# One block for dispatch and experts, and idle TensorE products between the first maxima, in a kernel of a state space layer, two soft mixtures of experts and a linear attention

## The diff under test

The experts' code moves into a class whose methods issue one step of each engine, and the dispatch's block runs these steps after its own loop. The experts use the dispatch's PSUM banks (`LB` for the hidden products, `MB` for the down products, `AG` for the slots). The tail of the last phase is put between the first expert steps of each engine. The first two pairs wait until the banks of the last four logits tiles have been read; the first four pairs wait for the slots of the first two phases, the others for all. Ahead of the first phase, TensorE now transposes all four groups first, and issues after each of the 16 maxima's products two products of 256 columns whose result nobody reads (four more after the turn); VectorE takes all reductions first and then the four subtractions (`tokens.low`).

```diff
+class Experts:
...
+    def __init__(self, nc, c, ctx, name, sT, eo, hidden_banks, down_banks, slot_banks):
...
+    def on_tensor(self, pe, j, slots_ready, banks_free, between):
...
+        if self.exists(j, 1):
+            slots_ready(pe, j + 1)
+            banks_free(pe, j + 1)
+            up(j + 1, 1 - pj, 0)
+            up(j + 1, 1 - pj, 1)
+        between()
+        if self.exists(j, -1):
+            to_slots(j - 1, 1 - pj)
+        if self.exists(j, 0):
+            down(j, pj, 0)
+            down(j, pj, 1)
...
+        experts = Experts(nc, c, ctx, f"{name}_exp", sT, eo, LB, MB, AG)
...
+            def keep_busy(times):
+
+                for _ in range(times):
+                    nc.tensor.matmul(AG[1][:, 0:2 * P], c.seh[:, 0:P], c.seh[:, 0:2 * P], start=True, stop=True)
+
...
             for g in range(tokens.HALF):
                 tokens.transpose(pe, g, LB[g])
-                if g:
-                    for k in range(CHUNKS):
-                        max_logit(0, CHUNKS * (g - 1) + k)
-            for k in range(CHUNKS):
-                max_logit(0, OPS - CHUNKS + k)
+            for k in range(OPS):
+                max_logit(0, k)
+                keep_busy(2)
             turn(0)
+            keep_busy(4)
...
-            total(NP - 1)
-            spread_inverse(NP - 1)
-            fold(NP - 1)
+            def slots_ready(pe, j):
+                if j % CHUNKS == 0:
+                    pe.wait_ge(slots_low, 2 if j < CHUNKS else NP)
+
+            def banks_free(pe, j):
+                if j < 2:
+                    for n in (STEPS - 4 + 2 * j, STEPS - 3 + 2 * j):
+                        wait_bank_read(pe, n)
+
+            def between(j):
+                def piece():
+                    if -1 <= j <= 1:
+                        (total, spread_inverse, fold)[j + 1](NP - 1)
+                    if j == 1:
+                        pe.wait_ge(slots_low, NP - 1)
+                    if j == 2:
+                        pe.wait_ge(slots_low, NP)
+                return piece
+
+            for j in range(-1, SB + 1):
+                experts.on_tensor(pe, j, slots_ready, banks_free, between(j))
...
+            for k in range(OPS):
+                peak(0, k)
             for g in range(tokens.HALF):
                 tokens.low(dve, g, LB[g])
-                if g:
-                    for k in range(CHUNKS):
-                        peak(0, CHUNKS * (g - 1) + k)
-            for k in range(CHUNKS):
-                peak(0, OPS - CHUNKS + k)
...
-            inverse(NP - 1)
-            weigh(NP - 1)
-            slots_lower(NP - 1)
+            for j in range(-1, SB + 1):
+                if -1 <= j <= 1:
+                    (inverse, weigh, slots_lower)[j + 1](NP - 1)
+                experts.on_vector(dve, j)
...
             keep(NP - 1)
-            slots_high(NP - 1)
+            for j in range(-1, SB + 1):
+                if j == 1:
+                    slots_high(NP - 1)
+                experts.on_scalar(act, j)
...
-            pool.wait_ge(tokens.xh_ready, tokens.NG)
...
             for j in range(-1, SB + 1):
-                body(j, j % 2)
...
+                experts.on_gpsimd(pool, j)
+            pool.wait_ge(experts.hid_lo, NE)
...
-            moe_dispatch(nc, c, f"{name}_disp", xh, xT, sT)
-        moe_experts(nc, c, f"{name}_exp", sT, eo)
+            moe_dispatch(nc, c, f"{name}_disp", xh, xT, sT, eo)
```

More of the change, by code:

```diff
@@ L410, in low, with sem, sb, exists @@
                                      ALU.subtract).then_inc(self.xT_ready, 1)
-def moe_dispatch(nc, c, name, xh, xT, sT):
+class Experts:
+    FB = FF // P
+    def __init__(self, nc, c, ctx, name, sT, eo, hidden_banks, down_banks, slot_banks):
+        def sem(what):
+            return nc.alloc_semaphore(f"{name}_{what}")
+        def sb(what, shape, dt=F32):
+            return ctx.enter_context(nc.sbuf_tensor(f"{name}_{what}", shape, dt))
+        FB = self.FB
+        self.nc, self.c, self.sT, self.eo = nc, c, sT, eo
+        self.gate, self.hid = sb("gate", [P, 2, 2, FB, P]), sb("hid", [P, 2, 2, FB, P])
+        self.hh, self.hl = sb("hh", [P, 2, 2, FB, P], F16), sb("hl", [P, 2, 2, FB, P], F16)
+        self.oT = sb("oT", [P, 2, BATCH, P])
+        self.HB = [[hidden_banks[2 * pj + e2].ap().rearrange("p (w k s) -> p w k s", w=2, k=FB) for e2 in range(2)]
+                   for pj in range(2)]
+        self.DB = [bank.ap()[:, 0:2 * P].rearrange("p (e s) -> p e s", e=2) for bank in down_banks]
+        self.OB = [bank.ap()[:, 0:2 * P].rearrange("p (b o) -> p b o", b=BATCH) for bank in slot_banks]
+        self.up_done, self.gate_ready, self.hid_ready, self.down_done = (
+            sem("up_done"), sem("gate_ready"), sem("hid_ready"), sem("down_done"))
+        self.hid_hi, self.hid_lo, self.biased, self.out_transposed = (
+            sem("hid_hi"), sem("hid_lo"), sem("biased"), sem("out_transposed"))
+        self.out_hi, self.out_lo = sem("out_hi"), sem("out_lo")
+    def exists(self, j, ahead):
+        return 0 <= j + ahead < SB
+    def on_tensor(self, pe, j, slots_ready, banks_free, between):
+        nc, c = self.nc, self.c
+        pj = j % 2
+        def weights(e, col):
+            return [w[:, e, col:col + P] for w in (c.ewh, c.ewl)]
+        def up(j, pj, e2):
+            e = 2 * j + e2
+            wait(pe, self.hid_ready, e - 3)
+            rows = [self.sT[:, j, half, :, e2 * SLOTS:(e2 + 1) * SLOTS] for half in range(2)]
+            for which in range(2):
+                for k in range(self.FB):
+                    last = split_product(nc, self.HB[pj][e2][:, which, k, :], weights(e, which * FF + k * P), rows)
+            last.then_inc(self.up_done, 1)
+        def down(j, pj, e2):
+            e = 2 * j + e2
+            pe.wait_ge(self.hid_lo, e + 1)
+            if e2 == 0:
+                wait(pe, self.biased, j - 1)
+            for k in range(self.FB):
+                last = split_product(nc, self.DB[pj][:, e2, :], weights(e, 2 * FF + k * P),
+                                     (self.hh[:, pj, e2, k, :], self.hl[:, pj, e2, k, :]), k == 0, k == self.FB - 1)
+            last.then_inc(self.down_done, 1)
+        def to_slots(j, pj):
+            pe.wait_ge(self.biased, j + 1)
+            wait(pe, self.out_lo, j - 1)
+            for b in range(BATCH):
+                last = nc.tensor.transpose(self.OB[pj][:, b, :], self.oT[:, pj, b, :], c.ident[:, :])
+            last.then_inc(self.out_transposed, 1)
+        if self.exists(j, 1):
[9 more added lines that the diff above has]
+            down(j, pj, 1)
+    def on_scalar(self, act, j):
+        nc, c, pj = self.nc, self.c, j % 2
+        def gelu(j, pj, e2):
+            e = 2 * j + e2
+            act.wait_ge(self.up_done, e + 1)
+            wait(act, self.hid_ready, e - 3)
+            for k in range(self.FB):
+                last = nc.scalar.activation(self.gate[:, pj, e2, k, :], self.HB[pj][e2][:, 0, k, :], ACT.Gelu,
+                                            bias=c.bgT[:, k, e:e + 1])
+            last.then_inc(self.gate_ready, 1)
+        def high(j, pj, e2):
+            e = 2 * j + e2
+            act.wait_ge(self.hid_ready, e + 1)
+            wait(act, self.down_done, e - 3)
+            nc.scalar.copy(self.hh[:, pj, e2, :, :], self.hid[:, pj, e2, :, :]).then_inc(self.hid_hi, 1)
+        def out_high(j, pj):
+            act.wait_ge(self.out_transposed, j + 1)
+            nc.scalar.copy(self.eo[:, :, j, 0, :], self.OB[pj][:, :, :]).then_inc(self.out_hi, 1)
+        if self.exists(j, 1):
+            gelu(j + 1, 1 - pj, 0)
+            gelu(j + 1, 1 - pj, 1)
+        if self.exists(j, -1):
+            out_high(j - 1, 1 - pj)
+        if self.exists(j, 1):
+            high(j + 1, 1 - pj, 0)
+            high(j + 1, 1 - pj, 1)
+    def on_gpsimd(self, pool, j):
+        def low(j, pj, e2):
+            e = 2 * j + e2
+            pool.wait_ge(self.hid_hi, e + 1)
+            wait(pool, self.down_done, e - 3)
+            self.nc.gpsimd.tensor_tensor(self.hl[:, pj, e2, :, :], self.hid[:, pj, e2, :, :], self.hh[:, pj, e2, :, :],
+                                         ALU.subtract).then_inc(self.hid_lo, 1)
+        if self.exists(j, 1):
+            low(j + 1, 1 - j % 2, 0)
+            low(j + 1, 1 - j % 2, 1)
+    def on_vector(self, dve, j):
+        nc, c, pj = self.nc, self.c, j % 2
+        def hidden(j, pj, e2):
+            e = 2 * j + e2
+            dve.wait_ge(self.gate_ready, e + 1)
+            wait(dve, self.hid_lo, e - 3)
+            for k in range(self.FB):
+                last = nc.vector.scalar_tensor_tensor(out=self.hid[:, pj, e2, k, :], in0=self.HB[pj][e2][:, 1, k, :],
+                                                      scalar=c.buT[:, k, e:e + 1], in1=self.gate[:, pj, e2, k, :],
+                                                      op0=ALU.add, op1=ALU.mult)
+            last.then_inc(self.hid_ready, 1)
+        def bias(j, pj):
+            dve.wait_ge(self.down_done, 2 * j + 2)
```

(43 more changed lines are left out.)

## The computation

```python
x = _layernorm(x, norm_g, norm_b)
se = _layernorm(slot_embeds, slot_g, slot_b) * scale          # 16 experts x 64 slots = 1024 slots
logits = jnp.einsum('bnd,esd->bnes', x, se)
dispatch = jax.nn.softmax(logits, axis=1)                     # over the 2048 tokens
combine = jax.nn.softmax(logits.reshape(B, N, -1), axis=-1)   # over the 1024 slots
slots = jnp.einsum('bnd,bnes->besd', x, dispatch)
gate = jax.nn.gelu(jnp.einsum('besd,edf->besf', slots, Wg) + bg[None, :, None, :], approximate=False)
up = jnp.einsum('besd,edf->besf', slots, Wu) + bu[None, :, None, :]
eout = jnp.einsum('besf,efo->beso', gate * up, Wd) + bd[None, :, None, :]
out = jnp.einsum('bns,bso->bno', combine, eout.reshape(B, -1, 128))
```

## The kernel as it stood

| what | value |
|---|---|
| median of three runs | 965.74 us (963.04 to 965.76) |
| the profiled execution's own time, and its span | 962.69 us, 960.6 us |
| TensorE busy | 844.6 us (88%) |
| VectorE, ScalarE, GpSimd busy | 677.1, 581.2, 423.6 us |
| one reduction of a maximum (L596), VectorE | 684 ns, x128 |
| one subtraction of 128x512 (L605), VectorE | 684 ns, x86 |
| distance of two products of 512 columns, at half and at full clock | 0.43 us (from 261.83 to 262.26), 0.22 us (from 268.94 to 269.16) |
| turn of the first maxima and row copy: from the last maximum to the first logits product | 2.6 us (from 258.01 to 260.60) |
| granted TensorE clock, mean | 0.95 of full |
| first mixture: dispatch, experts | from about 236 to 382 us, from 382 to about 403 us |

### Profiler output for the unedited kernel

One profiled execution on the slowest core, in us unless ns is written; L12 is line 12 of the kernel. 1 busy time (PEld: TensorE's weight loads), 2 busy tenths in 40 slices (PEclk: granted clock), 3 DMA queues, 4 the chain that ended last, 5 costly groups with the idle time before them and its releaser, 6 DMA issues. The chain is left out here.

```text
span 960.6 us, 18909 instructions
## 1 busy us (share of the span) xinstructions
PE 844.6 (88%) x5491; PEld 561.8 (58%) x5491; DVE 677.1 (70%) x1567; ACT 581.2 (61%) x1365; POOL 423.6 (44%) x388
## 2 busy tenths in 40 slices
PE   2659999995789998899997899996689998899998
PEld 1438777774244444767775466663234444867776
DVE  5747777766566652678887499998656653668886
ACT  3857676663357765767665555542357675766665
POOL 2148888885832221401111599895932221401111
PEclk9999999999599998999999799998599999999999
DMA  5011111110000000000000000000000000000000
GB/s 145 1 33 34 34 33 50 33 33 17 1 1 1 1 1 0 3 1 0 0 0 1 0 1 0 0 0 1 1 1 1 1 1 0 3 9 19 19 19 22
DMA packets 18795, 12.47 MB, mean 13 GB/s; under 512 B 3461, under 2 KB 18233, under 8 KB 18745
## 3 DMA queue, kind: packets, MB, share of 16 engines
q1 hardware_dynamic: 16040, 9.23, 3.4%
q0 software_dynamic: 544, 2.10, 0.7%
q10 hardware_dynamic: 2160, 0.53, 0.3%
HBM read 9.76 MB, written 2.10 MB: 12 GB/s over the span
## 5 line engine op out<-in xcount | busy, mean ns | idle before, releaser
L1010 POOL TENSOR_TENSOR x_res<-x_res,moe_comb_part 128x128 f32 (+1 forms) x64 | 29.2, 456 | 212.1 <-DVE x_res L993 212.1
L713 POOL TENSOR_TENSOR moe_disp_el<-moe_disp_e,moe_disp_eh 128x512 f16<-128x512 f32 x42 | 48.5, 1155 | 164.1 <-ACT moe_disp_e L669 164.1
L1030 ACT CAST moe_comb_eh<-moe_comb_T 128x512 f16<-128x512 f32 x128 | 68.7, 589 | 65.0 <-PE moe_comb_T L948 65.0
L596 DVE TENSOR_REDUCE moe_disp_mx<-moe_disp_M 128x1 f32<-128x512 f32 x128 | 83.7, 684 | 31.8 <-PE moe_disp_M L511 31.1
L971 DVE TENSOR_REDUCE moe_comb_nmx<-moe_comb_L 128x1 f32<-128x1024 f32 x64 | 78.3, 1224 | 32.4 <-PE moe_comb_L L938 32.4
L666 ACT ACTIVATE moe_disp_eh<-moe_disp_L 128x512 f16<-128x512 f32 x128 | 76.4, 597 | 28.7 <-PE moe_disp_L L501 28.0
L957 PE MATMUL moe_comb_O<-moe_eo,moe_comb_eh 128*128 128x256 f16 x512 | 91.2, 273 | 0.0
L959 PE MATMUL moe_comb_O<-moe_eo,moe_comb_el 128*128 128x128 f16 x512 | 87.8, 219 | 0.0
L605 DVE TENSOR_TENSOR moe_disp_el<-moe_disp_L,moe_disp_eh 128x512 f16<-128x512 f32 x86 | 58.5, 684 | 38.6 <-ACT moe_disp_L L672 38.6
L978 DVE TENSOR_TENSOR moe_comb_el<-moe_comb_T,moe_comb_eh 128x512 f16<-128x512 f32 x128 | 82.3, 685 | 3.6 <-ACT moe_comb_eh L1030 3.6
L1751 PE MATMUL att_CUM<-att_kv,upto 128*128 128x360 f32 (+1 forms) x192 | 79.6, 510 | 1.5 <-DVE att_w L1864 0.8
(11 more groups left out here) (322 smaller groups left out, 2378.3 us busy)
## 6 DMA issues: line engine op xcount, KB each, us to landing
x_res<-in_x_dram POOLq DMA_DIRECT2D x2, 1024.0 KB, 12.2
ssm_ew<-in_Wg SPq DMA_DIRECT2D x16, 128.0 KB, 2.0
ssm_ew<-in_Wu SPq DMA_DIRECT2D x16, 128.0 KB, 2.1
ssm_ew<-in_Wd SPq DMA_DIRECT2D x16, 128.0 KB, 2.2
out<-x_res SPq DMA_DIRECT2D x32, 64.0 KB, 1.6
se_nat<-in_slot_embeds ACTq DMA_DIRECT2D x1, 512.0 KB, 5.8
wp_nat<-in_in_proj_w SPq DMA_DIRECT2D x1, 384.0 KB
wout_nat<-in_out_proj_w SPq DMA_DIRECT2D x1, 128.0 KB
```

The source lines that it names most:

```text
L596: last = nc.vector.tensor_reduce(mx[:, j, c4:c4 + 1], MB[i % 2][:, :], AX.X, ALU.max).then_inc(maxed, 1)
L1030: nc.scalar.copy(eh[:, b, 4 * g:4 * g + 4, :], TB[g][:, :, :]).then_inc(hi_ready, 1)
```

## Measured

Faster: a run takes 2.5% less time than it did.

| kernel | median | ratio to before (95% interval) |
|---|---|---|
| before, beside the changed one | 964.39 us (962.53 to 965.76) | |
| changed | 940.1 us (938.6 to 942.1) | 0.9751 (0.9722 to 0.9779) |

The profiled execution of the changed kernel took 939.93 us, its span is 937.9 us. The kernel became 24.3 us faster by the medians, 22.7 us by the two spans.

The account below looks back on a forecast made before the run. The prediction took the dispatch's start to be bound by VectorE, with TensorE at half clock, and the border to hold a 7.4 us gap. It summed 2 x (4.5 + 5.5) = 20 us saved, giving 946 us, between 939 and 955.

Parts of the forecast that it names:

- 4.5 us per mixture stage at the start of the dispatch: Start of each dispatch: moved subtractions and a higher TensorE clock together save 4.5 us per stage.
- 5.5 us at the border: Between dispatch and experts: starting experts at once, with the tail between their steps, saves 5.5 us per stage.
- taking the four subtractions out from ahead of the last maximum: Dispatch start, VectorE: 2.7 us of subtractions then run beside the turn and row copy, saving about 2 us.
- The half clock in the first maxima: Dispatch start, TensorE: the clock rises only within the first maxima, which costs under 1 us.
- The second term: Dispatch start: 12 products ahead of the first transposition take 0.215 instead of 0.43 us each, 2.6 us less.
- The turn and the row copy: Dispatch start: they took 2.6 us from the end of the last maximum, with the subtractions to run beside them.
- the idle products to bring the clock up within the first maxima: Dispatch start: idle products fill TensorE at half clock, 0.85 us a maximum, so the clock rises.
- part of them fits into the pipeline's fill: Experts' start: the tail's 3 to 4 us stay on TensorE, but part fits into the pipeline's fill.
- the prediction's worst case: Clock stays half through the maxima, 13.6 us on TensorE; tail stalls ScalarE and VectorE for 7 us: 966 us.
- the half clock at the experts' start: Experts' start, TensorE: about 6 us at half speed should go too, worth 1 to 2 us.

## Looking back

### Why the kernel became faster, and how far the prediction was right

The prediction was 946 us (939 to 955), from 4.5 us per mixture stage at the start of the dispatch and 5.5 us at the border, the stretch from the last product of the dispatch to the first of the combine: 20 us in two stages. The kernel takes 940.1 us, 24.3 us less than before by the medians (ratio 0.9751, 0.9722 to 0.9779). **The main cause is that both mixture stages lost two stretches outside their steady part: 5.8 and 5.9 us at the start, where TensorE ran at half clock and VectorE did four subtractions ahead of the last maximum, and 5.4 and 5.6 us at the border, where the last phase's tail (total, spread, fold and the steps between them) ran alone.** The 105.74 us between them stayed as they were. With the new start alone in the two blocks of before, the kernel took 951.71 us; with the merged block alone, 952.66 us (before: 962.52 us). Each is about half of the gain.

**The start: right that order and clock both pay, too small in its size, and wrong in what raises the clock.** Of the 4.5 us forecast, about 2 were for taking the four subtractions out from ahead of the last maximum. The first logits product in fact came 2.9 and 3.1 us earlier, counted from the stage's first operation. The prediction left out that the old order also made VectorE wait twice for a transposition and its copy between the maxima, as these lines of the kernel before show:

```profile
247.56 0.69 DVE L409 TENSOR_TENSOR moe_xT<-moe_disp_L,moe_xT 128x512 f16<-128x512 f32 x1 [0.78 <-ACT moe_xT L405]
...
251.62 0.69 DVE L409 TENSOR_TENSOR moe_xT<-moe_disp_L,moe_xT 128x512 f16<-128x512 f32 x1 [0.78 <-ACT moe_xT L405]
```

These waits went with it, and the maxima were done 2.8 us earlier (21.36 us after the first stage's first operation before, 18.58 after). That is net of a cost that was left out too: with all 16 transpositions first, the first reduction began 8.21 instead of 7.68 us after that operation. The half clock in the first maxima was charged with up to 1 us. In the first stage the first three reductions began 0.86 us apart, against 0.62 on average later, so it cost about 0.5 us; in the second the clock rose under the first maximum. The second term, 2.6 us for twelve logits products at full instead of half clock, measured 2.9 and 2.8 us, since four transpositions behind them sped up too (0.60 instead of 1.04 us). The turn and the row copy had been put at 2.6 us from the end of the last maximum; these 2.6 us count from the turn's first product at 258.01, and from the end of the last maximum at 257.75 it is 2.9.

The prediction expected the idle products to bring the clock up within the first maxima. It came up there: the windows show 0.50 up to 247 us and 0.96 from 247 to 257. But without the idle products, and the order still new, it rose at about the same place, after 16 transpositions without a pause, and fell back to 0.50 at 251 us; the logits went out at half clock and the kernel took 944.85 us. So in this order the idle products held the clock and did not raise it. In the old order they did both: with them the clock was up from 250 us on, without them it was 0.50 from 243 to 266 us (first stage). The distances at the two levels, 0.43 and 0.22 us for 512 columns, are those at which TensorE runs at 1.2 and 2.4 GHz. The Trainium skill, TensorE: Matmul & The Clock Gate, in the section "Wait — 56ns, not 53.3ns?", gives 426.7 and 215.7 ns for them; this trace agrees.

Order and idle products are not a sum. With the old order and the idle products the kernel took 944.27 us, without either 952.66, with the new order alone 944.85, with both 940.1. By the profiles, the order counts for 1.7 and 1.2 us in the two stages beside the idle products and for 2.9 and 2.5 us without them: once the clock is up the turn takes 1.03 instead of 1.87 us, and the four subtractions, 2.5 us on VectorE, end last instead (TensorE waits 0.91 us for them).

**The border: right in its sum, with one term of it at the wrong place.** 5.5 us were forecast, 5.4 and 5.6 measured. The first expert product comes 0.22 us after the last of the dispatch instead of 7.74. Against that, the experts with the tail in them take 26.5 us instead of 24.5, although the tail's steps hold TensorE for 3.2 us (1.00 + 1.11 + 1.08): part of them fits into the pipeline's fill, as the prediction had said. With the tail run as a whole ahead of the experts in the one block, the kernel took 948.49 us, 8.4 us more, of which 4.0 and 4.3 us lie in the two borders. So the merge pays by the overlap. What is left against two blocks is 1.3 to 2.3 us per stage, and most of that is overlap as well: only 0.4 us pass between the end of the slots' last subtraction and the first expert product in the kernel before.

What the tail still costs shows on ScalarE. In its queue the copy of the folded slots stands ahead of the third pair's Gelu, and it waited 1.25 us for the fold, which TensorE issues behind the up products of that pair. The third Gelu began 4.35 us after the second, in both stages, against 2.14 us with the tail run first. From the first Gelu to the last it takes 18.06 us in the changed kernel and 16.08 us with the tail first; these 2.0 us are as much as the experts' stretch grew. So the prediction's worst case, a tail that stalls ScalarE in the experts' queue, did come, at 2 us and not at 7. No run moved this copy, so it isn't shown that the 2 us can be had.

ScalarE's table load for Gelu, 1.28 us, runs beside the first up products in both kernels (at 382.16 before, where TensorE begins at 382.20, and at 371.19 after). The Trainium skill, ScalarE: Activation LUTs, section "What ACT_TABLE_LOAD costs", has 1283 ns for the load; the traces agree. It adds a drain of about 1380 ns to every switch; no such gap shows here, as the load begins 0.02 us after ScalarE's copy has ended (371.17) and the Gelu 0.02 us after the load (372.47).

The prediction put the half clock at the experts' start at 1 to 2 us. That term failed. With idle products in the tail's waits, in the stage in which the clock held throughout, the experts took 24.55 us from their first product to the combine, against 24.59 with their start at half clock. What the clock gave there is 1.2 us in the tail ahead of them, with the fold at 1.13 instead of 2.07 us, from one stage of one profile. In the kernel before the fold took 1.68 and 1.83 us, so less was to be had. In the other stage the clock fell again 5.3 us after the first expert product and nothing was won (947.83 us in all). That the sum of 5.5 us came out is in part luck: the clock's term was nearly nothing in the experts, and the tail's 3.2 us on TensorE lengthened the experts' stretch by only 2.

**What stays open.** The distances in the profiles explain 22.7 us; the medians differ by 24.3 us. Against the kernel before in the two later sessions, 962.52 and 962.95 us, it would be 22.4 and 22.9. The stretches outside the marks, 620.55 us before and 620.57 after, lie between 619.8 and 621.3 us in all profiles, and the kernel before ranges from 960.5 to 966.09 us, so the rest isn't assigned.

### What to carry to other kernels

Where a phase's serial tail (sum, inverse, spread, scale) stands ahead of a stage whose first inputs are long ready, put its steps between that stage's first ones: here the steps still took their 3 us on TensorE, the next stage grew by 2 us, and the kernel won 4 us per border over running them first. Look then at each engine's queue for the step that waits longest; here it was ScalarE's copy behind the fold. Where another engine paces TensorE at a rate that leaves it half idle ahead of a burst, try to fill the gaps with products that cost less than the pace; here two products of 256 columns per reduction cost 0.2 us of TensorE's time in a 0.6 us beat at full clock and brought 2.8 us per stage. Before counting on both an order and a clock effect, ask which wait ends last with both in place: here they overlapped by 1.2 us per stage.

### What had not been expected

- The clock rose without the idle products as well, after 16 transpositions in a row, and was back at half 3 to 4 us later while TensorE still had one product of 0.22 us in about every 0.65 us. Getting the clock up and keeping it up were two things, and in the new order the idle products were needed for the second.
- With the tail run first and idle products in its waits, the same kernel lost the clock in one of its two stages and not in the other (0.50 at 382 to 384 us, 1.00 at the same place of the second stage), with the same instructions and distances, to 0.01 us, up to the fall. One stage of one profile is a weak witness for what a clock effect is worth.
- With the new start alone the border grew by 0.9 and 0.8 us, though its code had not changed: the clock fell earlier in the tail, and the fold took 2.07 us instead of 1.68 and 1.83. Why it fell earlier there isn't shown.
